# Post-norm four-layer model: the state space's store, residual and last batch, and shared expert layers ahead of the routed experts, reordered

### What is the reference?

```
x = layernorm(x + attention(x))
x = layernorm(x + moe0(x))
# state space, per batch; u, z, delta, B, C are projections of rmsnorm(x); 16 states, 256 channels
h = exp(delta * A) * h + (delta * u) * B        # scan over the 512 tokens
y = (sum over states of h * C + u * D) * silu(z)
x = layernorm(x + (x + y @ W_out))              # the block adds its own residual, hence 2 * x
# second mixture: 2 of 8 experts, and the shared one on every token
x = layernorm(x + sum(w_e * (silu(x @ Wg_e) * (x @ Wu_e)) @ Wd_e) + (silu(x @ Wsg) * (x @ Wsu)) @ Wsd)
```

### What does the change do?

1. The store of a batch's rows (`keep_rows`) is issued behind all 16 loads of the batch instead of ahead of the load for state 12.
2. For batches 0 to 2 the residual goes through TensorE: `project_out` starts each accumulation with a matmul of twice the identity (made once by GpSimd in the place of `wqk`) and the input's tile; ScalarE copies the sums from PSUM (`take_rows`, at its state 4); VectorE takes only the statistics (`row_stats`, at state 5), and GpSimd's `inverse_std` follows after its product 5.
3. The last batch's end works by halves: the last `hc` is split between GpSimd (half 0) and VectorE (half 1), gating follows half by half, the projection goes into two PSUM banks, addition and statistics follow by pairs of tiles, the norm is applied to two tiles by ScalarE and to two by VectorE, transposes, copies and router run by pairs, and the first part of `top_two` is split into two pieces between them.
4. The shared expert: `shared_down` of batch 0 moves from the last batch's end to behind the counts; of `shared_up` of batch 2 two blocks instead of three stand ahead of the transposes and two instead of one ahead of the counts. The base additions of batches 0 and 1 move to between the slots' experts and the table's copy.
5. ScalarE loads its SiLU table right after the exponentials of the gates.

```diff
+        twice = wqk
...
+        def out_bank(b, q):
+            return 1 if b == NB - 1 and q >= QT // 2 else LOOSE[1]
...
                 sp.wait_ge(*normed_set[l].at(b + 1))
+                if l and b == NB - 1:
+                    sp.wait_ge(half_normed, 1)
...
                     n = b * NS + j
-                    if b > 0 and j == 12:
-                        keep_rows(1, b - 1)
                     if n >= 4:
                         sp.wait_ge(hc_set, n - 3)
                     sp.dma_start(bc_all[j % 4], bc_rows[n:n + 1, :].to_broadcast([P, 2 * S])).then_inc(bc_loaded[j % 4], 16)
+                if b > 0:
+                    keep_rows(1, b - 1)
 
...
-                pe.wait_ge(*nT_set[l].at(b + 1))
+                if l and b == NB - 1:
+                    pe.wait_ge(turned_set, 2)
+                else:
+                    pe.wait_ge(*nT_set[l].at(b + 1))
...
-                    shared_up(l, 2, (3,))
+                    shared_up(l, 2, (2, 3))
...
                     shared_up(l, 3)
                 else:
+                    shared_down(l, 0)
                     shared_down(l, 1)
                     table()
...
 
             def project_out(b):
+                if b < NB - 1:
+                    pe.wait_ge(two, 1)
+                    pe.wait_ge(*layer_out[0].at(b + 1))
...
                 for q in range(QT):
+                    if b < NB - 1:
+                        mm_(ps[:, out_bank(b, q), q * P:(q + 1) * P], twice[:, :], x_tile(b * QT + q), start=True, stop=False)
                     for h in range(EH):
-                        last = mm_(ps[:, LOOSE[1], q * P:(q + 1) * P], yg[:, h, q * P:(q + 1) * P], w_out[:, h, :],
-                                   start=(h == 0), stop=(h == EH - 1))
-                last.then_inc(o_ps, 1)
+                        last = mm_(ps[:, out_bank(b, q), q * P:(q + 1) * P], yg[:, h, q * P:(q + 1) * P], w_out[:, h, :],
+                                   start=(h == 0 and b == NB - 1), stop=(h == EH - 1))
+                    if b == NB - 1 and q % 2:
+                        last.then_inc(o_tile, 1)
+                if b < NB - 1:
+                    last.then_inc(o_ps, 1)
...
+            def add_last():
+                n, j = NB * NS - 1, NS - 1
+                pe.wait_ge(hc_half, 1)
+                mm_(bank(7), ident[:, :], hc[j % 4][:, 1, :], start=False, stop=True).then_inc(y_half, 1)
+                pe.wait_ge(hc_set, n + 1)
+                mm_(bank(6), ident[:, :], hc[j % 4][:, 0, :], start=False, stop=True).then_inc(y_sum, 1)
+            def turn_last():
+                b = NB - 1
+                pe.wait_ge(half_normed, 1)
+                pe.wait_ge(*normed_set[1].at(b + 1))
+                pe.wait_ge(*nT_set[1].at(b))
+                for q in range(QT):
+                    last = tr(ps[:, (LOOSE[0], 1)[q // 2], q * P:(q + 1) * P], x_tile(b * QT + q), ident[:, :])
+                    if q % 2:
+                        last.then_inc(turned_ps, 1)
+            def route_last():
+                b = NB - 1
+                pe.wait_ge(tile_added, 2)
+                for q in range(QT):
+                    if q % 2 == 0:
+                        pe.wait_ge(turned_set, q // 2 + 1)
+                    last = mm_(ps[:, LOOSE[1], q * NE:(q + 1) * NE], nT_all[:, b * S + q * P:b * S + (q + 1) * P], gate[1][:, :],
+                               start=True, stop=True)
+                last.then_inc(logit_ps[1].sem, 1)
...
             add_up(NB * NS - 2, NS - 2)
-            pe.wait_ge(st_set, NB * NS)
-            shared_down(1, 0, (0, 1))
-            add_up(NB * NS - 1, NS - 1)
-            shared_down(1, 0, (2,))
+            add_last()
             project_out(NB - 1)
-            shared_down(1, 0, (3,))
-            shared_up(1, 2, (0, 1, 2))
-            turn_normed(NB - 1)
-            route_out(NB - 1)
+            shared_up(1, 2, (0, 1))
+            turn_last()
+            route_last()
             moe(1)
...
                 if l:
+                    act.preload_act_table(ACT.Silu)
                     act.wait_ge(*sT_set[1].at(3 * HB))
...
+            def apply_last():
+                b = NB - 1
+                act.wait_ge(*rstd_set[1].at(b + 1))
+                for q in range(QT // 2):
+                    last = A(x_tile(b * QT + q), pre[:, q, :], ACT.Identity, bias=shift[:, q:q + 1], scale=rstd[:, q:q + 1])
+                last.then_inc(half_normed, 1)
+            def copy_last():
+                at = (NB - 1) * S
+                for i in range(2):
+                    act.wait_ge(turned_ps, i + 1)
+                    last = cp(nT_all[:, at + i * 2 * P:at + (i + 1) * 2 * P], ps[:, (LOOSE[0], 1)[i], i * 2 * P:(i + 1) * 2 * P])
+                    last.then_inc(turned_set, 1)
+            def take_rows(b):
+                act.wait_ge(o_ps, b + 1)
+                cp(pre[:, :, :], tiles(bank(LOOSE[1]))).then_inc(o_added, 1)
...
                         soft_log(b + 1)
+                    if after and j == 4:
+                        take_rows(b - 1)
                     if after and j == 10:
...
             shared_silu(1, 2, (0, 1))
-            apply_norm(NB - 1)
-            router(1, NB - 1, LOOSE[0])
+            apply_last()
+            copy_last()
...
                         src = l2
+                        yield
                 done(V.tensor_tensor(mask.rearrange("p e t -> p t e")[:, own, :], oh[0][:, own, :], oh[1][:, own, :], ALU.add))
+                yield
...
                                     ALU.min, ALU.mult).then_inc(expert_set[l].sem, 1)
+                    if l:
+                        add_base(l, 0)
+                        add_base(l, 1)
...
                     add_base(l, 0)
-                add_base(l, 1)
-                if l:
+                    add_base(l, 1)
+                else:
                     add_base(l, 2)
...
+            def weigh_half():
+                n, j = NB * NS - 1, NS - 1
+                dve.wait_ge(st_set, n + 1)
+                dve.wait_ge(y_sum, n - 3)
+                V.tensor_tensor(hc[j % 4][:, 1, :], st[n % 3][:, 1, :], bc_all[j % 4][:, S:2 * S], ALU.mult).then_inc(hc_half, 1)
+            def gate_halves():
+                b = NB - 1
+                dve.wait_ge(zs_set, b * EH + EH)
+                dve.wait_ge(y_half, 1)
+                V.tensor_tensor(yg[:, 1, :], bank(7), zs[b % 2][:, 1, :], ALU.mult)
+                dve.wait_ge(y_sum, b * NS + NS)
+                V.tensor_tensor(yg[:, 0, :], bank(6), zs[b % 2][:, 0, :], ALU.mult).then_inc(yg_set, 1)
+            def add_tiles():
+                b = NB - 1
+                dve.wait_ge(*normed_set[1].at(b))
+                for i in range(2):
+                    two = slice(2 * i, 2 * i + 2)
+                    dve.wait_ge(o_tile, i + 1)
+                    V.scalar_tensor_tensor(out=pre[:, two, :], in0=x_seq(b)[:, two, :], scalar=2.0,
+                                           in1=tiles(bank(out_bank(b, 2 * i)))[:, two, :], op0=ALU.mult, op1=ALU.add).then_inc(tile_added, 1)
+                    dve.wait_ge(tile_added, i + 1)
+                    for q in (2 * i, 2 * i + 1):
+                        steps.mark(V.bn_stats(stats[:, q, :], pre[:, q, :]))
+                dve.wait_ge(dve_step, steps.n)
+                V.tensor_copy(stats_n[:, :], stats[:, :, 0])
+                for q in range(QT - 1):
+                    V.bn_aggr(mv[:, q, :], stats[:, q, :])
+                V.bn_aggr(mv[:, QT - 1, :], stats[:, QT - 1, :]).then_inc(stats_set[1].sem, 1)
+            def apply_half():
+                b = NB - 1
+                dve.wait_ge(rstd_last, 1)
+                for q in range(QT // 2, QT):
+                    last = V.tensor_scalar(x_tile(b * QT + q), pre[:, q, :], mv[:, q, 0:1], rstd[:, q:q + 1],
+                                           ALU.subtract, ALU.mult)
+                last.then_inc(normed_set[1].sem, 1)
+            def row_stats(b):
+                dve.wait_ge(o_added, b + 1)
+                norm_stats(lambda ins: ins.then_inc(stats_set[1].sem, 1))
...
                             gate_sum(b - 1)
-                        if after and j == 4:
-                            add_residual(b - 1)
+                        if after and j == 5:
+                            row_stats(b - 1)
...
                 states(b)
-            gate_sum(NB - 1)
-            add_residual(NB - 1)
+            weigh_half()
             dve.wait_ge(*logits_set[1].at(NB - 1))
-            top_two(0, EARLY)
-            add_base(1, 0)
+            best = top_two(0, EARLY)
+            next(best)
+            gate_halves()
+            add_tiles()
+            next(best)
+            apply_half()
             take_logits(1, NB - 1, LOOSE[1])
             moe(1)
...
-                    link(pw)
+                    if b < NB - 1:
+                        link(pw)
+                    else:
+                        pw.then_inc(rstd_last, 1)
+                        pool.wait_ge(rstd_last, 1)
...
```

(8 more changed lines are left out.)

10 lines of the change are left out of this document (7 added, 3 removed).

### What does the profiler show before the change?

The page is one execution under the profiler, slowest core; times in us unless marked ns, Lnnn a source line. Parts: engine busy times, 40 slices in busy tenths (PEclk is TensorE's granted clock), DMA queues, the critical chain, the costliest instruction groups (busy, mean ns, idle before and its releaser), DMA issues.

```text
span 717.0 us, 8658 instructions
## 1 busy us (share of the span) xinstructions
PE 578.1 (81%) x2522; PEld 343.5 (48%) x2522; DVE 413.8 (58%) x725; ACT 354.6 (49%) x626; POOL 384.9 (54%) x306
## 2 busy tenths in 40 slices
PE   6978779877888839769868976978784999999981
PEld 3657446655566414224323422433453576666650
DVE  2454771010003889999989998999477232222236
ACT  3444244443443375964875596668040344334433
POOL 1011226656662316895797689678432465655352
PEclk9999899999999969989988999999988999999996
DMA  3244001111113944434344335443000111111142
GB/s 103 86 138 148 16 15 43 44 35 46 39 37 94 377 173 146 146 139 153 123 137 145 117 123 188 124 134 141 0 16 15 34 38 42 35 36 38 27 120 61
DMA packets 35147, 65.77 MB, mean 92 GB/s; under 512 B 6111, under 2 KB 23207, under 8 KB 34464
## 3 DMA queue, kind: packets, MB, share of 16 engines
q1 hardware_dynamic: 29824, 51.19, 21.3%
q0 software_dynamic: 4992, 9.32, 5.1%
q10 hardware_dynamic: 288, 4.72, 1.8%
HBM read 57.60 MB, written 8.52 MB: 92 GB/s over the span
## 4 chain that ended last, share of the span: by engine, by line
PE 46%; issue 16%; DVE 15%; ACT 10%; POOL 6%; DMA 4%; another core or an unknown queue 1%; SPq 0%; POOLq 0%; DVEq 0%; ACTq 0%
PE ps L619 10%; PE ps L636 9%; PE ps L628 5%; PE ps L621 4%; PE ps L739 4%; PE ps L684 4%; DVE wide L1440 4%; POOL wide L1596 3%; DVE w L1440 2%; ACT work L1039 2%; POOL w L1596 2%; DVE ps L1433 2%; DVE work L1350 1%; DMA w<-bc_rows 1%
## 5 line engine op out<-in xcount | busy, mean ns | idle before, releaser
L1623 POOL DMA_INDIRECT rows<-xn_rows,source x78 | 76.1, 975 | 61.4 <-DVE dest L1287 38.2
L1440 DVE TENSOR_TENSOR_SCAN wide<-work,ps 128x1024 f32<-128x1024 f32 x43 | 98.2, 2284 | 1.3
L1308 DVE COPY xT<-ps 128x128 f32<-128x128 f32 x78 | 22.6, 292 | 114.3 <-PE ps L613 52.2
L739 PE MATMUL ps<-wide,ident 128*128 128x512 f32 x128 | 68.8, 665 | 22.0 <-POOL wide L1596 22.0
L1433 DVE TENSOR_TENSOR ps<-ps,w 128x1024 f32<-128x1024 f32 x64 | 78.9, 1233 | 10.2 <-DMA w<-bc_rows 3.8
L739 PE MATMUL ps<-w,ident 128*128 128x512 f32 x128 | 64.8, 630 | 19.6 <-POOL w L1596 19.6
L1313 DVE TENSOR_TENSOR wide<-wide,ps 128x512 f32<-128x512 f32 x39 | 26.9, 689 | 77.9 <-ACT wide L921 65.8
L1039 ACT ACTIVATE work<-work,a_neg 128x512 f32<-128x512 f32 x86 | 56.8, 711 | 26.0 <-DVE wide L1440 23.5
L1596 POOL TENSOR_TENSOR wide<-wide,w 128x1024 f32<-128x1024 f32 x22 | 51.9, 2361 | 31.7 <-DVE wide L1440 31.4
L1629 POOL DMA_INDIRECT y_choice<-yout,dest x40 | 40.4, 1010 | 47.1 <-ACT yout L835 32.4
L628 PEld LDWEIGHTS ps<-ident,wide 128*128 128x128 f32 x312 | 38.4, 141 | 44.6 <-issue 41.3
(11 more groups left out here) (249 smaller groups left out, 1135.6 us busy)
## 6 DMA issues: line engine op xcount, KB each, us to landing
w<-bc_rows SPq DMA_DIRECT2D x64, 512.0 KB, 3.7
w<-in_w ACTq DMA_DIRECT2D x2, 2304.0 KB, 9.6
w<-y_choice SPq DMA_DIRECT2D x16, 256.0 KB, 3.7
wg<-in_wg SPq DMA_DIRECT2D x1, 2304.0 KB, 11.1
wu<-in_wu SPq DMA_DIRECT2D x1, 2304.0 KB, 16.1
wd<-in_wd SPq DMA_DIRECT2D x1, 2304.0 KB, 21.0
rows<-xn_rows,source POOLq DMA_INDIRECT x78
work<-in_x SPq DMA_DIRECT2D x4, 256.0 KB, 2.7
```

What stands on the lines that cost most here:

```text
L739: last = mm_(bank(6 + h), ident[:, :], hc[j % 4][:, h, :], start=False, stop=(j == NS - 1))
L1440: V.tensor_tensor_scan(st[n % 3].rearrange("p h t -> p (h t)"), dA[n % 3].rearrange("p h t -> p (h t)"), dbu.rearrange("p h t -> p (h t)") ...
L1623: G.indirect_dma_start(out=xin[i % RING][:, :], out_offset=None, in_=xn_rows, in_offset=bass.IndirectOffsetOnAxis(ap=source[:, i:i + 1], a ...
```

### How fast was the old version?

| what | value |
|---|---|
| time, median of 3 runs | 716.82 us (716.35 to 718.37) |
| the profiled execution's own time | 718.9 us |
| its span | 717.0 us |
| busy TensorE, VectorE, ScalarE, GpSimd | 578.1, 413.8, 354.6, 384.9 us |
| first to last scan of the state space | 263.0 to 508.5 us |
| experts of the second mixture, full rhythm | 561.2 to 685.9 us |

### What was expected?

VectorE was taken to bound the state space, a serial chain the last batch's end, TensorE the experts. Gains 3.8 + 1.0 + 2.4 + 0.3 = 7.5 us from 716.82 gave 709.3; 8-in-10 range 705.8 to 714.0.

### Faster or slower?

New time over old: 0.9888, so faster.

The changed kernel took 710.07 us (median of 6 runs, 707.57 to 712.25), the kernel before 717.10 in the same comparison (6 runs, 716.35 to 718.94): 0.9888 of the time, 95% interval 0.9873 to 0.9904, so 7.0 us less, where 7.5 had been forecast.

The account below looks back on a forecast made before the run.

Parts of the forecast that it names:

- Part 1: State space, batches 1 and 2: moving the rows' store removes VectorE's load waits; gain 3.8 us, bounds 0.6 to 3.8.
- Part 2: States with statistics, residual moved off VectorE: gain 0.5 in batches 1 and 2, 0 in batch 3; 1.0 us, bounds 0 to 2.1.
- I cost all of it at nothing: State space: added matmuls, ScalarE's copy and later statistics cost 0; at most 1.0 us if ScalarE's decay comes late.
- Part 3: Last batch's end by halves: apply at 12.7 us after the last scan, logits at 15.4, 4.5 earlier.
- Part 4: Shared layers behind the logits: counts at 21.7 us, one-hot at 30.1 waiting for shared_down; gain 2.4, bounds 0.1 to 4.8.
- rival (b): Last batch's end: moved layers at 1.2 GHz take the gain back; end gives 0.1, whole 5.2, 711.6 us; chance 0.14.
- (a): Last batch's end: clock stays 2.4 GHz through the router; end gives 3.9, whole 9.0, 707.8 us; chance 0.12.
- Part 5: First expert: table load moved ahead of the experts; gain 0.3 us at most, taken as 0.3.
- (c): Starts of batches 2 and 3: the store comes back as a wait; 3.2 us lost, 712.5; chance 0.08.
- (e): State space: the store was not the cause, waits of 3.8 us stay; 713.1 us; chance 0.07.
- (d): Last batch's end: TensorE stays at 1.2 GHz from projection to one-hot, 13.9 us later; 725.8 us; chance 0.07.

Follow-up runs that it names:

- the store alone: The kernel before with only the rows' store moved behind the 16 loads: 715.43 us, ratio 0.9957.
- old places: The changed kernel with all shared layers back in their places of the kernel before, the halves kept: 711.14 us, ratio 0.9910.
- after: The changed kernel with all five parts, against the kernel before: 710.07 us, ratio 0.9888.
- its repetition: The changed kernel timed once more without an edit, against the kernel before: 711.18 us, ratio 0.9887.
- no copy: The changed kernel without VectorE's small copy of the statistics in batches 0 to 2: 707.43 us, ratio 0.9849.
- the end alone: The changed kernel with store and residual changes undone, leaving the last batch's end, shared layers' places and table load: 712.37 us, ratio 0.9928.
- three blocks: The changed kernel with three shared_up blocks ahead of the transposes: 708.48 us; also without the small copy: 709.58; and with three extra matmuls too: 708.46.
- its three variants: The kernel before with only the store moved (715.43 us), only the residual on TensorE and ScalarE (720.04), or only the table load moved (719.94).

### Why was the prediction right, and where its steps were off?

**Part 1 was right.** 3.8 forecast, 3.6 in its stage and 3.1 timed. The starts of batches 2 and 3, which might have cost 0 to 1.6 each, cost nothing in any trace that has this part. One reading of the prediction is wrong without harm: issued at 358.37 and 5.3 long, the load would land some 3 us ahead of the product due at 366.9, not 8.

**Part 2: the states right, the sum wrong.** Forecast were states of 5.0, 5.0 and 6.1, measured 4.95, 4.91 and 6.04, with the copy ending where GpSimd's product ends (0.36, 0.32 and 1.45). The run without it confirms its price. The step that failed is "I cost all of it at nothing". Two costs stand in its place. First, the added matmuls delay what queues behind them on TensorE: the normalisation ends 43.98 us behind the batch's first product instead of 43.09, and where the store still stands ahead of the load this comes back as part of the longer wait (7.1 instead of 3.8). Second, the gating of batches 2 and 3 meets TensorE's sums in the kernels with both parts, 0.9 in the mean, each time with the clock still at 0.50 in these sums. Part 1 takes away the slack ahead of that gating; whether part 2 also brings the low clock there, or the one trace of the store alone had luck at its two starts, stays open. I had looked at whether TensorE has time in the stage's mean, not at its queue in that place nor at what VectorE asks of it next. So 1.0 became about 0.3 in its stage and nothing that the times can tell, and alone the part costs 1.6. No run holds parts 1 and 2 without the end.

**Part 3: right up to the apply.** Second half gated at 6.05 (measured 6.04), projection's end at 8.15 (8.14), apply at 12.7 (12.59), all with state 62 at the low clock as in before; in the six traces (old places aside) where these sums ran at the full clock the apply stood at 11.0. Then the clock fell: TensorE, busy 6.28 of the 9.0 us before, had a granted 0.63 over 515.5 to 524.8, so mostly its lower level, and the router took 1.85 instead of the 1.03 of the full-rate traces, and the logits stood at 16.40 instead of 15.4. The split of the last product was worth nothing at this clock, as costed.

**Part 4: the binding step named wrongly.** Counts at 22.8, bound by TensorE's blocks as forecast, but 1.1 later than 21.7. The one-hot was to wait for `shared_down`; its 64 matmuls took 7.31, not 8.2, and ended at 29.9, while VectorE needed 8.95 from the counts to the one-hot instead of 8.0. Of that, 0.98 is one operation of 128x8 values (L1318, 1.15 instead of 0.17) that met GpSimd's product of the last block. Prediction and profile thus differ in which engine is last at 31.75. In this profile the end gave 0.95 to the gather, nearer to rival (b) (0.1) than to the forecast (2.4). The third block, which the change moved behind the logits, held the counts up there; ahead of the transposes TensorE had 1.93 us to spare for its 1.72. The prediction's sums for the one-hot do not quite close (21.7 and 8.2 give 29.9, not 30.1; the terms of (b) give 32.6, not 32.4), but nothing hangs on these 0.2.

**Yet the end as a whole, with the table load, gave 5.2 when timed**, more than the 2.4 + 0.3. The term was mis-sized because I took one course of the clock for it. With one and the same code behind the last scan, the gather stood at 40.2 and 40.4 (after, its repetition), 38.4 (no copy) and 35.4 (the end alone), along with the clock of the sums, the router and the blocks; with three blocks at 36.6 three times, with the old end (before and its three variants) at 41.2 to 42.0. After's executions spread over 4.7 us, but those of before over 2.6 to 8.1 in the four comparisons, so the spread alone proves nothing of the end. So forecast and rivals (a) and (b) are not alternatives: traces of the same code behind the last scan lie near (b) and beyond (a). The 5.2 would need most executions to lie nearer to (a); that is not shown, since only single executions were profiled.

**Part 5 was near its size in rows** (0.4 at the low clock against 0.3), and timed at 1.9 with an interval that begins at 0.4; in its one trace the rest lies with the clock of the first expert step, which the prediction had left out.

**The sum** was right in part by luck, because these errors cancelled: 3.1 and 5.2, with nothing to tell from part 2, against 3.8 + 1.0 + 2.7 forecast. Rivals (c) and (e) fell with the store's run, (d) with the windows: 1.00 from 506.5 to 515.5, where (d) needed 0.5 from the projection on.

### What carries over to other kernels?

In a queue, a store that waits for a signal holds up every load behind it: look for the load whose own condition had long been met, and put the store behind it. Work moved to an engine that has time on average still delays what queues behind it in that place. When the engine that sets a stage is made faster, look at what it asks of the others next, in its own order of work; the saving of one state can turn into a wait at another, or enlarge a wait that is still there. A serial stage at a changing TensorE clock has no single price: give it the range between the rows at either clock, and take more than one profile before crediting an edit inside it. Before moving work away from a serial stage, look where its engine stands idle anyway: a piece that fits in there costs nothing.

### What did the runs show of the hardware?

**Some very small VectorE operations are held until a GpSimd product ends.** The 128x4 copy took 1.45 instead of 0.17 us, the 128x8 operation L1318 1.15 instead of 0.17. With the last product whole on GpSimd, a 128x96 product took 2.35 instead of 0.26 us, beginning 0.10 behind GpSimd's and ending 0.11 behind it:

```profile
502.36 2.34 POOL L1727 TENSOR_TENSOR w<-wide,w 128x1024 f32<-128x1024 f32 x1 [0.23 <-DVE wide L1564]
```

```profile
502.46 2.35 DVE L1279 TENSOR_TENSOR eq<-logits,mm 128x96 f32<-128x96 f32 x1
```

Not every operation is: in after a reduction of 128x96 values to 128x12 took 0.24 at 502.61, beside GpSimd's product, and 0.25 at 504.26, without one. In the other order GpSimd is the one held: its half product of 128x512 took 1.77 in after, from 502.05, where VectorE's half (0.69) had begun at 502.00; alone such a product takes 1.27. The Trainium skill (SBUF — State Buffer, "Who interferes with whom") says that whichever comes first keeps the shared ports for its whole instruction; the traces agree in both orders. The prediction had this for the copy, but took the copy as given: one needless operation of a few values cost 1.8 us in three states. It did not have it for L1318.

**The same code varies with TensorE's clock.** The router's eight small matmuls took 1.03 to 1.85, the sums of one state 1.98 to 3.65, and the stage from the last scan to the gather 35.4 to 40.4 us with no edit in it.
